# Experts stage: who rounds the high halves of the scan's weights, and when the end of an adding store is awaited

**Profile.** One profiled execution on the slowest core, in us unless ns is written; L12 is line 12 of the kernel. 1 busy time (PEld: TensorE's weight loads), 2 busy tenths in 40 slices (PEclk: granted clock), 3 DMA queues, 4 the chain that ended last, 5 costly groups with the idle time before them and its releaser, 6 DMA issues. The chain is left out here.

```text
span 5317.2 us, 90241 instructions
## 1 busy us (share of the span) xinstructions
PE 4920.9 (93%) x29800; PEld 4141.4 (78%) x29800; DVE 3689.3 (69%) x4831; ACT 2716.8 (51%) x4241; POOL 1364.7 (26%) x1342
## 2 busy tenths in 40 slices
PE   7899976999999999489999999999995999999998
PEld 3565456999888888377878778888874999999987
DVE  3666565887777788467777777777774666666688
ACT  1111213555544477366666666666652555555576
POOL 1222023777677611011111111111120111111011
PEclk9998987999999999599999999999996999999999
DMA  1000025999988897465666575666534766676697
GB/s 71 24 0 24 16 75 224 307 306 299 299 287 292 268 309 249 150 226 187 198 217 197 187 225 188 196 206 210 189 110 169 222 197 198 198 205 199 196 316 266
DMA packets 353404, 1051.01 MB, mean 198 GB/s; under 512 B 36944, under 2 KB 88528, under 8 KB 351600
## 3 DMA queue, kind: packets, MB, share of 16 engines
q1 hardware_dynamic: 306272, 905.33, 51.3%
q0 software_dynamic: 47056, 144.73, 9.4%
HBM read 933.26 MB, written 121.11 MB: 198 GB/s over the span
## 5 line engine op out<-in xcount | busy, mean ns | idle before, releaser
L1503 DVE TENSOR_TENSOR experts_a_wlo<-experts_a_raw,experts_a_whi 128x1024 fp32r<-128x1024 f32 x483 | 703.9, 1464 | 140.8 <-ACT experts_a_whi L1457 125.6
L1503 DVE TENSOR_TENSOR experts_b_wlo<-experts_b_raw,experts_b_whi 128x1024 fp32r<-128x1024 f32 x483 | 588.4, 1225 | 199.3 <-ACT experts_b_whi L1457 181.7
L1457 ACT ACTIVATE experts_a_whi<-experts_a_raw 128x1024 fp32r<-128x1024 f32 x483 | 510.4, 1057 | 207.9 <-PE experts_a_down_bank L1580 114.7
L1457 ACT ACTIVATE experts_b_whi<-experts_b_raw 128x1024 fp32r<-128x1024 f32 x483 | 510.2, 1057 | 207.4 <-PE experts_b_down_bank L1580 114.8
L2512 PE MATMUL groups_proj_bank<-groups_hhi,groups_wp 128*128 128x512 f32 x1280 | 542.7, 424 | 30.7 <-DMA groups_hlo<-turned_x 17.9
L1578 PE MATMUL experts_a_up_bank<-experts_a_xhi,experts_a_whi 128*128 128x256 f32 x1792 | 508.9, 284 | 3.7 <-DVE experts_a_wlo L1503 3.3
L1578 PE MATMUL experts_b_up_bank<-experts_b_xhi,experts_b_whi 128*128 128x256 f32 x1792 | 508.0, 283 | 3.0 <-DVE experts_b_wlo L1503 3.0
L1579 PE MATMUL experts_b_up_bank<-experts_b_xlo,experts_b_whi 128*128 128x256 f32 x1792 | 507.9, 283 | 0.0
L1580 PE MATMUL experts_b_up_bank<-experts_b_xhi,experts_b_wlo 128*128 128x256 f32 x1792 | 507.9, 283 | 0.0
L1579 PE MATMUL experts_a_up_bank<-experts_a_xlo,experts_a_whi 128*128 128x256 f32 x1792 | 507.8, 283 | 0.0
L1580 PE MATMUL experts_a_up_bank<-experts_a_xhi,experts_a_wlo 128*128 128x256 f32 x1792 | 507.8, 283 | 0.0
(11 more groups left out here) (466 smaller groups left out, 11789.5 us busy)
## 6 DMA issues: line engine op xcount, KB each, us to landing
experts_a_raw<-in_experts SPq DMA_DIRECT2D x483, 512.0 KB, 5.3
experts_b_raw<-in_experts SPq DMA_DIRECT2D x483, 512.0 KB, 4.4
groups_wp<-wsplit SPq DMA_DIRECT2D x320, 512.0 KB, 4.4
wsplit<-experts_a_wtwo POOLq DMA_DIRECT2D x132, 512.0 KB, 5.2
groups_L<-cum_rows SPq DMA_DIRECT2D x128, 512.0 KB, 4.6
groups_wo<-wsplit SPq DMA_DIRECT2D x128, 512.0 KB, 5.3
experts_a_wraw<-in_wall POOLq DMA_DIRECT2D x132, 256.0 KB, 6.1
groups_rising<-rise_rows SPq DMA_DIRECT2D x192, 128.0 KB, 3.9
```

The source lines that it names most:

```text
L1457: act.activation(whi[r][:, :], raw[c][:, :], ACT.Copy).then_inc(s_hi[r], 1)
L1503: return dve.tensor_tensor(out=out, in0=whole, in1=hi.bitcast(F32), op=ALU.subtract)
```

**Timings so far.**

| what | value |
|---|---|
| time, median of 3 runs (lowest, highest) | 5308.56 us (5308.15, 5321.32) |
| profiled execution: its time, its span | 5318.79 us, 5317.2 us |
| PE, DVE, ACT, POOL busy, share of the span | 93%, 69%, 51%, 26% |
| mean granted TensorE clock, share of full speed | 0.952 |
| experts_a, 861.5 to 1846 us (large slots): mean clock, DMA share, GB/s | 0.98, 0.91, 304 |
| experts_b, 4101.8 to 5047 us (large slots): mean clock, DMA share, GB/s | 1.00, 0.71, 207 |
| highest DMA rate seen in experts_a (861 to 932 us), GB/s | 409 |
| TensorE's turns of rows in two large slots of experts_b, one after the other | 4146.87 and 4207.23 us, so 60.4 us a slot |

**Computes.**

```python
x = x + _L0_attn_a_ref(_layernorm(x), ...)
x = x + _L0_ffn_ref(_layernorm(x), gate_w, w1, w2, w3)      # experts_a
x = x + _L0_attn_b_ref(_layernorm(x), ..., W_in, W_out)      # the scan; its weights are W_in, W_out
x = x + _L0_ffn_ref(_layernorm(x), gate_w, w1, w2, w3)      # experts_b

def _L0_ffn_ref(x, gate_w, w1, w2, w3):                      # E = 8, TOP_K = 2, D = 512, M = 1792
    ...
    x_rep_sort = jnp.take(x_flat, sort_idx // TOP_K, axis=0)
    h = jax.lax.ragged_dot(x_rep_sort, w1, group_sizes)
    h = jax.nn.silu(h) * jax.lax.ragged_dot(x_rep_sort, w3, group_sizes)
    out_sort = jax.lax.ragged_dot(h, w2, group_sizes)
    ...
```

**Modification.** The rounding of the scan's chunks to their high half goes from GpSimd (a multiply by ones) to ScalarE (a copy), one chunk at each odd chunk c = 1, 3, ..., 17 of a large slot, behind ScalarE's own `whi` rounding. GpSimd keeps the subtraction, the store and the load. And GpSimd's wait for the end of an adding store, with the release of `ys` (`s_free`), leaves the end of `add` and becomes a function `added`, called in the next slot: after the gather, and where there are scan chunks after the first three of them. Slot 0 and the first small slot are taken out of their loops for it.

```diff
@@ pool
                         in_=ys[:, t, :], in_offset=None, compute_op=ALU.add).then_inc(s_add[t], 16)
+
+            def added(s, kind):
+
                 for t in range(kind):
                     pool.wait_ge(s_add[t], 16 * s + 16)
                 pool.sem_inc(s_free, 1)
...
-                def split_later(t, more, stored=True):
+                def split_later(t, more):
                     for r in range(BUFS):
                         j = t * BUFS + r
-                        pool.wait_ge(s_wraw[r], 16 * t + 16)
-                        if stored:
-                            pool.wait_ge(s_wst[r], 16 * t)
-                        pool.tensor_tensor(out=wtwo[r][:, 0, :].rearrange("p (a k) -> p a k", k=P),
-                                           in0=wraw[r][:, :].rearrange("p (a k) -> p a k", k=P),
-                                           in1=con["ones"][:, :].unsqueeze(1).to_broadcast([P, D // P, P]),
-                                           op=ALU.mult).then_inc(s_whi, 1)
                         pool.wait_ge(s_whi, j + 1)
...
-            def slot(s, i, kind, later, times=0, first=False, last=False):
+            def slot(s, i, kind, later, earlier, times=0, last=False):
                 if later:
...
                     gather(s + 1, i + 1 if later == kind else 0, later)
+                    if earlier and not times:
+                        added(s - 1, earlier)
                     for k in range(times):
-                        split_later(s * TIMES + k, not (last and k == times - 1), not (first and k == 0))
+                        split_later(s * TIMES + k, not (last and k == times - 1))
+                        if earlier and k == 0:
+                            added(s - 1, earlier)
                     add(s, i, kind)
...
@@ scalar
-            def slot(s, i, kind, later):
+            def round_later(t, r, stored):
+
+                act.wait_ge(s_wraw[r], 16 * t + 16)
+                if stored:
+                    act.wait_ge(s_wst[r], 16 * t)
+                act.activation(wtwo[r][:, 0, :], wraw[r][:, :], ACT.Copy).then_inc(s_whi, 1)
+
+            def slot(s, i, kind, later, times=0, first=False):
                 cols, turns_x, turns_a = columns(kind), x_turn(kind), a_turn(kind)
                 for c, (n, q) in enumerate(chunks):
                     if c + AHEAD < NCH or later:
                         round_(*at(s, c + AHEAD))
+                    if c % 2 and c // 2 < BUFS * times:
+                        k, r = divmod(c // 2, BUFS)
+                        round_later(s * TIMES + k, r, not (first and k == 0))
```

More of the change, by code:

```diff
@@ L1416, in slot @@
                     gather(s + 1, i + 1 if later == kind else 0, later)
+                    if earlier and not times:
+                        added(s - 1, earlier)
                     for k in range(times):
-                        split_later(s * TIMES + k, not (last and k == times - 1), not (first and k == 0))
+                        split_later(s * TIMES + k, not (last and k == times - 1))
+                        if earlier and k == 0:
+                            added(s - 1, earlier)
                     add(s, i, kind)
                 elif out is None:
+                    added(s - 1, earlier)
                     add(s, i, kind)
+                    added(s, kind)
                 else:
+                    added(s - 1, earlier)
                     pool.wait_ge(T.filled(("x", 1)), T.last(s, ("x", 1)))
@@ L1432, in _ @@
             if split:
-                slot(0, 0, LARGE, LARGE, TIMES, first=True)
+                slot(0, 0, LARGE, LARGE, None, TIMES)
                 with pool.Fori(1, SPLITS) as s:
-                    slot(s, s, LARGE, LARGE, TIMES)
-                slot(SPLITS, SPLITS, LARGE, LARGE, LAST_TIMES, last=True)
+                    slot(s, s, LARGE, LARGE, LARGE, TIMES)
+                slot(SPLITS, SPLITS, LARGE, LARGE, LARGE, LAST_TIMES, last=True)
                 for s in range(SPLITS + 1, FULL - 1):
-                    slot(s, s, LARGE, LARGE)
+                    slot(s, s, LARGE, LARGE, LARGE)
             else:
[L1440 to L1445, removed]
+                slot(0, 0, LARGE, LARGE, None)
+                with pool.Fori(1, FULL - 1) as s:
+                    slot(s, s, LARGE, LARGE, LARGE)
+            slot(FULL - 1, FULL - 1, LARGE, SMALL, LARGE)
+            slot(FULL, 0, SMALL, SMALL, LARGE)
+            with pool.Fori(1, SINGLES - 1) as i:
+                slot(i + FULL, i, SMALL, SMALL, SMALL)
+            slot(SLOTS - 1, SINGLES - 1, SMALL, None, SMALL)
             if split:
@@ L1497, in _ @@
                 round_(0, c)
-            every_slot(act, slot)
+            if split:
+                slot(0, 0, LARGE, LARGE, TIMES, first=True)
+                with act.Fori(1, SPLITS) as s:
+                    slot(s, s, LARGE, LARGE, TIMES)
+                slot(SPLITS, SPLITS, LARGE, LARGE, LAST_TIMES)
+                for s in range(SPLITS + 1, FULL - 1):
+                    slot(s, s, LARGE, LARGE)
+                slot(FULL - 1, FULL - 1, LARGE, SMALL)
+                with act.Fori(0, SINGLES - 1) as i:
+                    slot(i + FULL, i, SMALL, SMALL)
+                slot(SLOTS - 1, SINGLES - 1, SMALL, None)
+            else:
+                every_slot(act, slot)
         @block.vector
```

**Forecast.** GpSimd, not TensorE, was taken to set the pace in the first experts stage's large slots. Of 46.4 us over the second stage, 45 were counted: 5308.6 - 45 = 5263.6, predicted as 5264 us, range 5254 to 5284.

**After the run.** New time over old: 0.991, so faster.

| | before | changed |
|---|---|---|
| time, median of 4 runs (lowest, highest), us | 5312.05 (5308.15, 5321.32) | 5267.31 (5260.51, 5267.68) |
| profiled execution, its time, us | 5318.79 | 5267.09 |

The ratio is 0.991, 95% interval 0.9893 to 0.9927: faster by 45 us by the medians.

What follows compares the result with a forecast made beforehand.

Steps and rivals of the forecast that it cites:

- The pace: First experts stage, large slots: GpSimd's round of 66.8 us, against TensorE's 60.4 us a slot, sets the pace.
- The mechanism: First experts stage: GpSimd falls behind slot by slot, gathers go out late, TensorE waits for rows 8 times, 30.6 us.
- The size: First experts stage against the second, turn to turn: 46.4 us more, nearly all to be gained, less 1 or 2 us.
- The lower clock: TensorE, first experts stage: it returns from each wait at a lower clock, about 16 us of the 46.4.
- GpSimd's new round: Large slots, first experts stage: 66.8 - 11.7 - 8.6 = 46.5 us, well under TensorE's 60.4.
- nine copies: ScalarE, large slots: half-size roundings, about 5 us a slot, in time in which it waits for TensorE.
- The DMA rate: First experts stage: same bytes at 60.4 us a slot, rising to about 330 GB/s, where 409 was seen.
- The strongest way to the other side: Late scan chunks delay ScalarE's rounding; TensorE stalls some 4 us in 15 slots, ending near 5325 us; slower given 0.03.

**Why the prediction was right.**

**The main cause.** In the first experts stage GpSimd needed 65.4 us for its round in a slot (mean of twelve rounds, 996.82 to 1781.48 us), and TensorE 60.3 us for the slot. The gather of the next rows stands in that round, so it came some 5 us later in each slot, until from 1280 us on TensorE waited for it, 8 times and 30.6 us, and ran at GpSimd's pace, 65.5 us a slot. The change shortens the round below TensorE's slot. The waits are gone (0 for gathered rows after the fill), the stretch from the first to the last turn of rows fell from 1167.0 to 1119.9 us, and the program from 5312 to 5267 us, ratio 0.991 (0.9893 to 0.9927). That the pace is the cause is shown from both sides: with the wait for the store put back the kernel took 5269 us, with the rounding put back on GpSimd 5272 us, and with the rounding back and four more multiplies a slot, which make the round 65.8 us as a mean with no wait for the store in it, 5311 us, the time of before.

**The pace.** The prediction took one round, 66.8 us, for GpSimd's pace, and it was one of the longer ones: they range from 63.0 to 67.4 us. GpSimd so lost about 5 us a slot and not 6.4. The mechanism stays as it was forecast, and the forecast time does not use the 66.8.

**Which part did it.** Either alone was enough (ratio 0.9925 for both). The rounding takes some 12 us out of a round, the wait 8.6 us in the round that was read (7.8 as a mean), and only some 5 us were too many. The second part adds at most a few us, which the times do not tell from nothing.

**The size.** The prediction took the second experts stage, which has no scan chunks, as the yardstick: 46.4 us between the two stretches, of which it counted 45 and left 1 or 2 for a remaining wait. None remained: the stretch fell by 47.1 us and the medians by 44.7. The forecast 5264 us started from 5308.6, the median of three runs, where four gave 5312.05; that is why the time came out 3 us above it although the gain was met. The size also follows from the pace: from the first late turn to the last, eight slots took 65.5 us where they now take 60.3, which is 41 us; the first late turn was 2.9 us late, and behind the last one the matmuls lost 2.1 us; 46 us in all.

**The lower clock.** The prediction split the 46.4 us into 30.6 us of waits and about 16 us of lower clock, and had TensorE come back at a lower clock each time. The split was only a difference, and the trace bears it out in part: behind six of the eight waits, and not behind the other two (2.78 and 0.97 us), the matmuls were slow, 13.0 us in all. The length of a wait alone does not decide it, since it happened behind one of 2.57 us. After a wait of 4.7 us the 512-column matmuls start 0.43 us apart and not 0.23, which are the steps of the 1.2 and the 2.4 GHz level, and the same work takes 6.01 us and not 3.19. The Trainium skill, page "TensorE: Matmul & The Clock Gate", section "Wait — 56ns, not 53.3ns?", gives 426.7 and 215.7 ns from start to start for a 512-column matmul at the two levels; this trace has 427 ns at the lower level, which agrees, and 229 ns at the higher, some 6% more. Naming the clock as a term of its own was harmless only because the measured difference was taken whole: TensorE ran at GpSimd's pace, so without the slow matmuls the waits would have been longer instead (argued, not run).

**GpSimd's new round.** It was put at 46.5 us. In the round from 1113.35 to 1174.80 us (61.5 us) GpSimd sits idle for 20.2 us waiting for ScalarE or, by its place ahead of the add, for the results (1.74 + 2.09 + 2.10 + 2.08 + 0.95 + 1.88 + 1.80 + 7.56), so about 41.3 us are its own. The term was 5 us too large. About 2.5 us of that are the subtraction of a scan chunk, which also became shorter (1.8 us in the median where it was 2.2), and about 1.3 us that the nine roundings with the gaps behind them had taken 13.0 us and not 11.7; the rest was not traced. It changed nothing, as anything under 60 is enough.

**ScalarE.** It was given about 5 us a slot for nine copies; one took 0.623 us, so 5.6 us. They fell into its waiting time, as forecast: TensorE has no wait for a low half after the fill. The DMA rate was forecast at about 330 GB/s and was 320 from 861.5 to 1799 us, with no wait to show for it.

**The strongest way to the other side**, ScalarE held up by the load of a scan chunk and TensorE behind it, did not come in the changed kernel. It is a real mechanism, though: with the wait for the store put back ahead of the gather, ScalarE waited for such loads 15 times, 23.8 us in all, 6.1 us at the longest, and four of TensorE's slots became longer by it, 5.9 us together. That TensorE would lose some 4 us in each slot was too dark a view: most of ScalarE's waits left no trace in TensorE's slots.

**What to carry to other kernels.**

Where an engine does a slot's chores in program order, add up its whole round, waits included, and compare it with the slot of the engine that should set the pace: a helper that is 26% busy over the whole program can still be the slowest in one stage. A lag of some us a slot shows only once the slack is used up, here after six slots; from then on the stage runs at the helper's pace, and the loss is the difference of the two for each slot that is left. The waits and the slower matmuls are how it shows in the trace, and are not to be priced one by one. Take the round as a mean of several: here single ones range from 63.0 to 67.4 us, and the mean is 65.4. Once the round is under the slot, further savings on it buy nothing, so of two remedies the simpler one will do; a twin stage without the side task is the best yardstick for the gain.

**What the runs showed of the hardware.**

VectorE's subtraction and GpSimd's passes slow each other down. In the kernel before, VectorE's subtraction of 128x1024 takes 1.21 us with no pass of GpSimd beside it, and 2.02 us across the end of GpSimd's rounding and the start of its subtraction, which takes 2.17 us:

```profile
1153.56 1.21 DVE L1503 TENSOR_TENSOR experts_a_wlo<-experts_a_raw,experts_a_whi 128x1024 fp32r<-128x1024 f32 x1
...
1155.35 2.02 DVE L1503 TENSOR_TENSOR experts_a_wlo<-experts_a_raw,experts_a_whi 128x1024 fp32r<-128x1024 f32 x1
...
1156.36 2.17 POOL L1402 TENSOR_TENSOR experts_a_wtwo<-experts_a_wraw,experts_a_wtwo 128x512 fp32r<-128x512 f32 x1
```

GpSimd's subtraction, on 128x512, took 1.3 us at best and 2.2 us in the median before; its multiply by ones mostly kept 1.3 us. VectorE's, on 128x1024, took 1464 ns as a mean with GpSimd making both passes, 1304 with one, 1225 in the stage without them, and 1581 with both and the four additional multiplies. How the passes meet counts too: with one pass, but the wait for the store put back at the end of the add, it was 1385. The row of the kernel with the additional multiplies, from its page:

```profile
L1542 DVE TENSOR_TENSOR experts_a_wlo<-experts_a_raw,experts_a_whi 128x1024 fp32r<-128x1024 f32 x483 | 759.8, 1581 | 109.7 <-ACT experts_a_whi L1477 89.4
```

This agrees with the Trainium skill, page "SBUF — State Buffer", section "Who interferes with whom", which says that a VectorE instruction with two inputs in SBUF contends with a GpSimd instruction that reads SBUF. Here it cost VectorE up to 0.36 us a chunk (1581 - 1225), and no time of the program that the runs can tell: with the rounding on GpSimd and the round short enough, 1478 ns went with 5272 us.
